# A transformer layer with fp4-rounded weights: one wait of the output projection loosened, four x loads moved ahead of a weight load

## The edit

Two edits. Tile 0 of the output projection waits for `dve_mult` of 14 instead of 15: for the first half of pair 6 and block 0 of pair 7, no longer for the second half of pair 6. In the SyncE queue the loads of x tiles 9 to 12, with the two weight slots that stand among them (each loads one weight job and transposes another), now stand ahead of the load of the first six tiles of `wuT` from DRAM (1.5 MB); tile 9 moves ahead of the first of the two slots as well.

```diff
             load_xt(7)
             block_spread(3)
             load_xt(8)
+            load_xt(9)
+            w_slot(W_OUTP + 1)
+            load_xt(10)
+            load_xt(11)
+            w_slot(W_OUTP + 2)
+            load_xt(12)
             sp.wait_ge(pe_block, 4 * NP)
             for k in range(2):
                 sp.wait_ge(l_wst[k], st_n(66 + k))
@@
                 in_=wuT_d[:, 0:6144].rearrange("p (n c f) -> p n c f", c=KC,
                                                f=128)).then_inc(l_wu, 16)
-            w_slot(W_OUTP + 1)
-            load_xt(9)
-            load_xt(10)
-            load_xt(11)
-            w_slot(W_OUTP + 2)
-            load_xt(12)
             load_xt(13)
             load_xt(14)
             x_transpose(0)
@@
                     if i == 0:
                         te.wait_ge(l_wo, 64)
                         te.wait_ge(act_unit, LAST_QK + 1)
-                    if i % 4 == 0:
+                    if i == 0:
+                        te.wait_ge(dve_mult, N_MULT)
+                    elif i % 4 == 0:
                         te.wait_ge(dve_mult, N_MULT + i // 4 + 1)
```

## The computation

```python
# S = 2048 tokens, D = 1024, 16 heads of 64, DFF = 2816; one batch element per core
x = x + attention(layernorm(x)) @ Wo + bo        # causal, with RoPE
z = layernorm(x)
gate = fp4_linear(z, w_gate)                     # both operands rounded to FP4
y    = fp4_linear(z, w_up)                       # in blocks of 16 along the row
h    = silu(gate) * y
x    = x + fp4_linear(h, w_down)
```

## The kernel as it stood

| what | value |
|---|---|
| median of 3 runs | 1143.39 us (1142.67 to 1221.25) |
| profiled execution, its own time | 1143.29 us |
| its span, core 2, the slowest | 1141.7 us |
| spans of the cores | 1123.3 to 1141.7 us |
| mean granted TensorE clock, cores 0 to 3 / 4 to 7 | 0.970 / 0.977 (medians) |
| busy share of the span | PE 90%, DVE 85%, ACT 61%, POOL 13% |
| PE busy, 590 to 605 us / 605 to 620 us / 620 to 645 us / 645 to 690 us | 14.95 / 7.29 / 22.88 / 22.42 us |
| DVE busy, the same stretches | 12.43 / 2.29 / 24.09 / 32.56 us |
| DMA moved, the same stretches | 237 / 209 / 269 / 183 GB/s |

### One profiled run, no edit

The page is one execution under the profiler, slowest core; times in us unless marked ns, Lnnn a source line. Parts: engine busy times, 40 slices in busy tenths (PEclk is TensorE's granted clock), DMA queues, the critical chain, the costliest instruction groups (busy, mean ns, idle before and its releaser), DMA issues.

```text
span 1141.7 us, 17224 instructions; the slowest of 8 cores (1123.3 to 1141.7 us)
## 1 busy us (share of the span) xinstructions
PE 1025.7 (90%) x5585; PEld 415.0 (36%) x5640; DVE 973.1 (85%) x935; ACT 692.8 (61%) x914; POOL 144.2 (13%) x138
## 2 busy tenths in 40 slices
PE   1999999999999898975996758999999999999996
PEld 0443333333333232321332224444444444444442
DVE  4699987778897989997875968999999999999974
ACT  3778878787878888885763733444444444444430
POOL 1111121111111111111100101111111111111110
PEclk9999999999999999996998878999999999999998
DMA  8967776666778685778789862233333323323212
GB/s 218 272 145 176 161 159 151 148 143 170 169 171 173 154 162 140 135 192 202 170 242 224 214 214 57 56 77 77 76 79 80 68 67 73 82 71 71 55 45 62
DMA packets 185911, 154.18 MB, mean 135 GB/s; under 512 B 152928, under 2 KB 157024, under 8 KB 185184
## 3 DMA queue, kind: packets, MB, share of 16 engines
q1 hardware_dynamic: 180048, 137.87, 50.9%
q0 software_dynamic: 3904, 8.39, 4.6%
q10 hardware_dynamic: 1872, 6.82, 1.8%
HBM read 95.50 MB, written 26.35 MB: 107 GB/s over the span
## 4 chain that ended last, share of the span: by engine, by line
PE 64%; DMA 10%; DVE 10%; issue 7%; SPq 4%; ACT 3%; POOL 1%; DVEq 0%; ACTq 0%; POOLq 0%
PE ps L901 13%; PE ps L912 13%; PE ps L930 12%; PE ps L783 6%; PE ps L836 5%; PE ps L803 5%; PE ps L772 3%; PE ps L820 3%; PE ps L873 2%; DVE qx L1189 2%; DMA qx<-wd 1%; PE ps L810 1%; ACT PT L1015 1%; DMA rb<-rscr 1%; DVE qs_bm L1176 1%
## 5 line engine op out<-in xcount | busy, mean ns | idle before, releaser
L1015 ACT ACTIVATE PT<-ps 128x1024 bf16<-128x1024 f32 (+1 forms) x320 | 280.5, 910 | 56.6 <-PE ps L810 38.1
L901 PE MATMUL ps<-wgT,xqT 128*128 128x512 bf16 (+1 forms) x768 | 172.4, 368 | 22.7 <-DMA wgT<-qq 9.9
L912 PE MATMUL ps<-wuT,xqT 128*128 128x512 bf16 (+1 forms) x768 | 169.5, 364 | 0.0
L930 PE MATMUL ps<-wdT,hqT 128*128 128x512 bf16 x704 | 160.3, 385 | 6.4 <-DMA hqT<-hqb 6.4
L1569 POOL TENSOR_SCALAR qs_bmc<-qs_bm 128x64 f32<-128x64 f32 (+1 forms) x68 | 76.2, 1121 | 549.5 <-DVE qs_bm L1176 549.5
L803 PE MATMUL ps<-qk 64*128 64x512 bf16 (+3 forms) x640 | 117.3, 361 | 29.2 <-ACT PT L1015 25.1
L783 PE MATMUL ps<-xlT,wqk 128*128 128x512 bf16 x476 | 135.6, 383 | 5.0 <-issue 3.3
L1081 ACT ACTIVATE h_u<-ps,rstd 128x512 f32<-128x512 f32 (+1 forms) x96 | 62.4, 650 | 113.9 <-PE ps L901 113.9
L836 PE MATMUL ps<-PT,vat 128*64 128x512 bf16 (+3 forms) x640 | 122.4, 380 | 0.3 <-ACT vat L1025 0.2
L901 PEld LDWEIGHTS ps<-wgT,xqT 128*128 128x128 bf16 x768 | 75.7, 99 | 106.6 <-issue 29.3
L1085 ACT ACTIVATE h_y<-ps,rstd 128x512 f32<-128x512 f32 (+1 forms) x96 | 62.5, 651 | 79.6 <-PE ps L912 79.5
(11 more groups left out here) (89 smaller groups left out, 1281.8 us busy)
## 6 DMA issues: line engine op xcount, KB each, us to landing
qx<-wu SPq DMA_DIRECT2D x22, 512.0 KB, 4.1
qx<-wg SPq DMA_DIRECT2D x22, 512.0 KB, 4.6
x_a<-x SPq DMA_DIRECT2D x16, 512.0 KB, 15.3
qx<-wd SPq DMA_DIRECT2D x16, 512.0 KB, 4.4
x_t<-x SPq DMA_DIRECT2D x16, 512.0 KB, 7.7
out<-x_t SPq DMA_DIRECT2D x16, 512.0 KB, 2.8
sw<-qk SPq DMA_DIRECT2D x56, 128.0 KB, 2.4
rb<-rscr SPq DMA_DIRECT2D x28, 256.0 KB, 4.1
```

What stands on the lines that cost most here:

```text
L901: mm = te.matmul(g_bank[k][:, 0:cn], xqT[t % 2].ap()[:, kc, :], wgT.ap()[:, n0:n1, kc, :], start=(kc == 0), stop=(kc == KC - 1))
L912: mm = te.matmul(u_bank[k][:, 0:cn], xqT[t % 2].ap()[:, kc, :], wuT.ap()[:, n0:n1, kc, :], start=(kc == 0), stop=(kc == KC - 1))
L930: mm = te.matmul(psO[t % 2][:, nh * 512:(nh + 1) * 512], hqT[q % NH].ap()[:, jj, :], wdT.ap()[:, 4 * nh:4 * nh + 4, j, :], start=(j == 0), ...
L1015: c.activation(PT[n % NPT].ap()[:, :, o:512], PS[n % 2].ap().rearrange("p (h f) -> p h f", h=2)[:, :, o:512], AFT.Exp, bias=-12.0, scale=0.125
```

## A guess before measuring

The feed-forward part was taken as bound by TensorE; ahead of it, 3 to 6 us plus 11 to 14 us give 14 to 20 us, less about a third some 13 us: 1130 us, range 1121 to 1140 us.

## Timing with the edit

New time over old: 0.9924, so faster.

The changed kernel takes 1138.32 us in the median, against 1144.71 us for the kernel before in the same comparison; the ratio is 0.9924, with a 95% interval of 0.9899 to 0.9949. That is 8.7 us, and the interval reaches from 5.8 to 11.6 us (1144.71 us times one minus each bound). Some executions of every kernel, here one on each side (1221.25 and 1267.68 us), run longer with a lower granted clock on some of the cores; the ratios, their intervals and the means over executions further down leave them out, while the two medians, which lie only 6.4 us apart, hold them. The forecast was 1130 us, a gain of 13, in a range of 1121 to 1140 us.

A forecast was written before the change was run, and what follows sets the result against it.

The forecast's parts named there:

- The feed-forward part keeps its length: Feed-forward part: bound by TensorE, busy 440.85 of 452 us, it keeps its length, so its end moves with its start.
- The first edit is worth 3 to 6 us: Output projection's tile 0: TensorE starts up to 7.5 us earlier; VectorE, nearly full behind it, keeps 3 to 6 us.
- The second edit, x tiles 9 to 12 loaded ahead of the 1.5 MB load of `wuT`, is worth 11 to 14 us: SyncE queue: tile 9's load issued near 590 us removes almost all of VectorE's 14.16 us wait, 11 to 14 us.
- A third is given back: SyncE queue: moved load can hold first activation tile's transpose and x tile 15; a third off 14 to 20 us.
- The slower end: SyncE queue: transpose held 9.42 us, tile 15 14.16 us; 23.6 us against a gain of 14, about 1153 us.

## Review

### Why the prediction was right in its range and wrong in its shares

**The outcome.** The change brings 8.7 us (ratio 0.9924, interval 0.9899 to 0.9949). The main cause is the loosened wait of the projection's tile 0: alone it brings 5.3 us (ratio 0.9954, interval 0.9934 to 0.9974). The reordered queue alone brings 3.8 us (ratio 0.9967, interval 0.9945 to 0.9989). These intervals overlap, but the spans of the cores, averaged over 10 to 27 executions of each kernel, have the same order: 5.1 us for the wait, 3.2 us for the queue. The forecast, 13 us with 1121 to 1140 us as the range, had the direction, but gave the larger share to the reordering. That 1138.32 us still lies in the range, 1.7 us under its upper end, owes something to luck: the reordering was overrated by 5 to 8 us, and only the width of the range, down to a gain of 3 us, took that up. The sum itself is off too: a third off 14 to 20 us leaves 9 to 13 us, and the forecast took the top.

**The feed-forward part keeps its length: right.** From the transpose of the second activation tile to the end it takes 466.8 us before and 467.7 us after, as a mean of the cores, and 467.2 to 468.1 us in four kernels that vary the change. So what is won ahead of it reaches the end, to about a microsecond.

**The first edit is worth 3 to 6 us: right.** TensorE's wait ahead of tile 0 fell from 8.4 us in the mean of the cores (5.9 to 10.1) to 0.95 us. By VectorE's sum of x tile 7, 5.4 us of that were left (68.9 to 63.5 us). The reason given, that VectorE is nearly full behind that point and will not keep all, is shown in part: TensorE, 7.1 us earlier at tile 0, lost 1.7 us to the end of attention, as its waits there grew from 0.9 to 2.8 us; 0.8 us of the growth stood for VectorE's sum of tile 0, 1.1 us for ScalarE's exponentials. The granted clock is no rival, 0.92 and 0.93 over that stretch.

**The second edit, x tiles 9 to 12 loaded ahead of the 1.5 MB load of `wuT`, is worth 11 to 14 us, since VectorE's wait of 14.16 us for x tile 9 goes almost wholly: this step failed.** The wait did go, but it had been read from the slowest core. The eight cores waited there between 2.8 and 14.2 us, 6.8 us in the mean, and between tiles 7 and 9 the change saves 6.2 us in the mean, not 14. Nor is a wait on VectorE worth its length: in the stretch from tile 7 to tile 15 TensorE projects eight tiles at 4.30 us each, 34.4 us, and with the 1.5 MB load put behind tile 15, where hardly a wait for x was left, the stretch took 34.2 to 34.6 us on every core. Before, it took 34.5 to 46.1 us, 38.5 in the mean. So the most that any order of the queue could win there is estimated at 4.1 us in the mean, and three cores, with a wait of 2.8 or 2.9 us, had nothing to win: they stood at 34.5 or 34.6 us already. Core 0 is one of them; its sums of tiles 7, 9 and 15 in the kernel before are 34.56 us apart from first to last:

```profile
599.34 1.21 DVE L1333 TENSOR_TENSOR x_t<-x_t,ps 128x1024 f32<-128x1024 f32 x1
...
610.23 1.22 DVE L1333 TENSOR_TENSOR x_t<-x_t,ps 128x1024 f32<-128x1024 f32 x1 [2.89 <-DMA x_t<-x]
...
633.90 1.22 DVE L1333 TENSOR_TENSOR x_t<-x_t,ps 128x1024 f32<-128x1024 f32 x1 [0.59 <-PE ps L877]
```

On the other five cores the stretch is longer than 34.5 us by the wait less 2.8 us, to within 0.4 us: a wait of 6.49 us gives 38.1 us, one of 10.17 us 41.8, one of 14.16 us 46.1. The first 2.8 us of the wait cost nothing.

**A third is given back, as the moved load holds what now stands behind it: right in kind, named at the wrong place.** The prediction feared for the transpose of the first activation tile and for x tile 15. What was hit is x tile 13, the first load behind the moved one: it waits 1.0 to 5.1 us on the cores, 3.7 in the mean. Tile 9 to tile 13 grew from 16.9 to 21.3 us, 4.4 of the 6.2 us saved. Two runs show that it is this load. With it put behind tile 15 no core waited for the load of tile 13, and tile 7 to tile 15 fell from 36.5 to 34.2 us. With its bytes sent twice in the same place the wait for tile 13 became 14.6 us in the mean, and the gain was lost (ratio 1.002, interval 1.0002 to 1.0039).

The landing times of the transfers have the same: on the slowest core the 1.5 MB load issued at 612.03 us landed after 15.2 us, and two x tiles issued from 612.52 us on landed after 17.6 us in the median; it is 13.1 to 17.6 us on the eight cores. With the 1.5 MB load behind them, tiles 12 to 14 took 7.6 to 11.3 us, and with its bytes sent twice ahead of them tiles 13 and 14 took 23.6 to 27.2 us. The Trainium skill, page "DMA: Bandwidth & Descriptors", section "Queues, rings and completion order", says that all hardware DMAs of SyncE share one ring on each DMA engine, and that an engine takes a ring's descriptors in order; with these landings, and with the 10.9 us that the doubled bytes added, the traces agree.

**The slower end, 23.6 us lost to a held transpose and a late x tile 15 against 14 won: did not come.** The transpose of the first activation tile took 1.35 us to issue on the slowest core and at most 1.83 us on any, not 9.42. The load of x tile 15 was held 7.87 us in its issue on the slowest core, where VectorE had no wait for that tile, as its wait for tile 13, 4.83 us, came ahead; two other cores waited 0.3 and 1.7 us for tile 15.

**What stays open.** Putting the load behind tile 15 takes the waits for tile 13 away, but the time (ratio 0.9914, interval 0.9882 to 0.9947) cannot be told from that of the change. The mean spans, 1126.4 and 1127.8 us, lie 1.4 us apart with a standard error of 1.2 us. Of the 2.3 us won between tiles 7 and 15, 0.6 us went again behind tile 15, where TensorE now waited 0 to 2.2 us for the late load, and 0.7 us stands ahead of tile 7, where that move touches nothing. Whether the load could stand at a place that costs neither was not tried.

### What to carry to other kernels

Before a wait is counted as a gain, look for the engine that sets the floor of the same stretch: here VectorE's wait of up to 14.2 us was worth only what of it lay above 2.8 us, as TensorE's 4.30 us per tile set the pace. Read the wait on all cores, not on the slowest alone, where here it was twice the mean. The load moved down the queue here cost time at the x tiles issued next behind it, so ask first which of the loads behind has slack.

### What the runs showed that was not expected

A DMA transpose behind a large load can hold the queue that issues it. On the slowest core one took 9.42 us to issue behind the 1.5 MB load in the kernel before, and 17.32 us behind that load and its copy, where the shortest take 1.2 to 1.4 us. In the changed kernel the transpose behind the load took 1.3 to 1.8 us on the eight cores, and the plain x load behind that transpose was held instead, 2.0 to 7.9 us. It need not be a load of that size: on core 6 of the changed kernel a transpose took 4.75 us ahead of the 1.5 MB load, behind loads of 512 KB. What decides which transfer is held stays open. The queue's issue times, and not only the landings, show where a large load has moved.
